# Halved filler matmuls, earlier weight copies and fetches, and casts moved out of the expert blocks

## The diff under test

Fillers: project and values are cut in two halves; the second runs two units after the first, with the rotation of the projection before it. ScalarE evicts a projection two units later, and VectorE does the fillers' work of a unit ahead of its quotients and masks. The last rotation of a step moves to unit 2 of the next. Expert blocks: the copies of a block go two to a slice (slices 3 to 7 instead of 3 to 10), the three fetches for the block after next are issued at slices 4, 5 and 7 instead of 6, 9 and slice 1 of the next block; add_rows goes from slice 3 to 2, the table's rows from 5 to 3. Between the stages: slice 7 is queued before scatter(2), and slice 8 only after the first tokens' gather. Casts: two in stage one, once x is loaded, and 40 in the attention steps; none in the expert blocks.

```diff
@@ -33,8 +33,7 @@
 NE = NB * NS
 ROW = 6144
 NCS = 6
-CAST_AT = [0, 5, 10, 15, 20, 25, 30, 36]
-CAST_IN = {1: 36, 4: 37, 7: 38, 10: 39, 13: 40, 16: 41}
+CAST_AT = [2, 8, 14, 20, 26, 32, 37, 42]
 ER = 2176
 SKIP = 1.0e6
 WBASE = 16512
@@ -468,6 +468,7 @@
                 weights(1)
                 value_weights(1)
                 g.dma_start(rwS[:], rw_d[:, :, :]).then_inc(S["rw_in"], 16)
+                g.wait_ge(S["x7"], 64)
                 for n in range(CAST_AT[0]):
                     cast(n)
 
@@ -502,12 +503,9 @@
                     residual(T)
                 scatter(1)
                 g.wait_ge(S["av"], 640)
-                for s in range(5, 7):
+                for s in range(5, 8):
                     first(s, PA[s])
                 scatter(2)
-                g.wait_ge(S["x2_st"], 32)
-                for s in range(7, 9):
-                    first(s, PA[s])
                 scatter(3)
 
                 def rows_of(b):
@@ -562,15 +560,18 @@
 
                 g.wait_ge(S["sorted"], 1)
                 g.wait_ge(S["scat"], 16 * 32)
-                for b in range(3):
-                    rows_of(b)
+                rows_of(0)
                 for i in range(4):
                     g.wait_ge(S[f"hst{i}"], 64)
                 tokens(0)
-                tokens(1)
+                g.wait_ge(S["x2_st"], 32)
+                first(8, PA[8])
                 g.wait_ge(S["wmm"], 32)
                 first(9, PA[9])
                 first(10, PA[10])
+                rows_of(1)
+                rows_of(2)
+                tokens(1)
                 for i in range(4):
                     g.wait_ge(S[f"xo{i}"], 64)
                 for s in range(3):
@@ -579,19 +580,15 @@
                     for s in range(NS):
 
                         g.wait_ge(S["dmm"], NS * b + s + 1)
-                        if s == 7 and b in CAST_IN:
-                            cast(CAST_IN[b])
                         if s == 0 and b + 2 < NB:
                             tokens(b + 2)
-                        if s == 1 and 1 <= b < NB - 1:
-                            ahead(b + 1, 2)
-                        if s == 3 and b:
+                        if s == 2 and b:
                             add_rows(b - 1)
                         if s in (4, 6, 8, 10) and s - 1 < 3 + NCS and b + 1 < NB:
                             pair(b + 1, s - 1)
-                        if s in (6, 9) and b + 2 < NB:
-                            ahead(b + 2, s // 3 - 2)
-                        if s == 5 and b + 3 < NB:
+                        if s in (4, 5, 7) and b + 2 < NB:
+                            ahead(b + 2, (s - 3) // 2)
+                        if s == 3 and b + 3 < NB:
                             rows_of(b + 3)
                         if s >= 3 + NCS and b + 1 < NB:
                             single(b + 1, s)
@@ -603,16 +600,16 @@
                 bT = [psA[i][:, :].bitcast(BF16) for i in range(2)]
                 bF = [psF[i][:, :].bitcast(BF16) for i in range(2)]
 
-                def project(hp, n):
+                def project(hp, n, part):
 
                     g = 12 * hp + n
                     kind, c = KQ[n]
-                    if n == 0:
+                    if n == 0 and part == 0:
                         p.wait_ge(S[f"wkq{hp % 2}"], 32 * (hp // 2 + 1))
-                    if g:
+                    if g and part == 0:
                         p.wait_ge(S["kev"], g)
                     t0 = 512 * c if kind == "k" else 1024 * c
-                    for dt in range(DT):
+                    for dt in range(4 * part, 4 * part + 4):
                         if kind == "q":
                             lhsT = wq[hp % 2][:, dt, :]
                         elif c % 2:
@@ -620,7 +617,8 @@
                         else:
                             lhsT = wk[hp % 2][:, dt, 0:128]
                         ins = p.matmul(psF[0][:, :], lhsT, lnT[:, dt, t0:t0 + 512], start=(dt == 0), stop=(dt == DT - 1))
-                    ins.then_inc(S["kmm"], 1)
+                    if part:
+                        ins.then_inc(S["kmm"], 1)
 
                 def turn(hp, n):
 
@@ -630,18 +628,18 @@
                         p.wait_ge(S["f1_out"], f1.n)
                     p.matmul(psF[1][:, :], perm_m, kb[:, g % 2, :], start=True, stop=True).then_inc(S["pmm"], f1.up())
 
-                def values(q, m):
-
-                    if m == 0:
+                def values(q, m, t):
+
+                    if m == 0 and t == 0:
                         p.wait_ge(S[f"wv{q % 2}"], 16 * (q // 2 + 1))
-                    if f1.n:
+                    if f1.n and t == 0:
                         p.wait_ge(S["f1_out"], f1.n)
-                    for t in range(2):
-                        for dt in range(DT):
-                            ins = p.matmul(psF[1][:, 256 * t:256 * t + 256],
-                                           lnT[:, dt, 128 * (2 * m + t):128 * (2 * m + t) + 128], wv[q % 2][:, dt, :],
-                                           start=(dt == 0), stop=(dt == DT - 1))
-                    ins.then_inc(S["vmm"], f1.up())
+                    for dt in range(DT):
+                        ins = p.matmul(psF[1][:, 256 * t:256 * t + 256],
+                                       lnT[:, dt, 128 * (2 * m + t):128 * (2 * m + t) + 128], wv[q % 2][:, dt, :],
+                                       start=(dt == 0), stop=(dt == DT - 1))
+                    if t:
+                        ins.then_inc(S["vmm"], f1.up())
 
                 def tokens_turned(tt):
 
@@ -659,18 +657,22 @@
                 for c in range(8):
                     n0 = kq(c)
                     p.wait_ge(S["ln_T"], 4 * c + 4)
-                    project(0, n0)
+                    for part in range(2):
+                        project(0, n0, part)
                     if c < 7:
                         tokens_turned(4 * c + 4)
-                    values(0, 2 * c)
+                    for t in range(2):
+                        values(0, 2 * c, t)
                     if c < 7:
                         tokens_turned(4 * c + 5)
                     turn(0, n0)
                     if c < 7:
                         tokens_turned(4 * c + 6)
                     if c % 2 == 0:
-                        project(0, n0 + 1)
-                    values(0, 2 * c + 1)
+                        for part in range(2):
+                            project(0, n0 + 1, part)
+                    for t in range(2):
+                        values(0, 2 * c + 1, t)
                     if c < 7:
                         tokens_turned(4 * c + 7)
                     if c % 2 == 0:
@@ -725,18 +727,22 @@
                         gu = SU * k + u
                         scores(gu)
                         if u in A_AT:
-                            n = A_AT[u]
+                            project(k + 1, A_AT[u], 0)
+                        if u - 2 in A_AT:
+                            n = A_AT[u - 2]
                             if n:
                                 turn(k + 1, n - 1)
-                            project(k + 1, n)
+                            elif k:
+                                turn(k, 11)
+                            project(k + 1, n, 1)
                         if u in B_AT and k < 6:
-                            values(k // 2 + 1, 8 * (k % 2) + B_AT[u])
+                            values(k // 2 + 1, 8 * (k % 2) + B_AT[u], 0)
+                        if u - 2 in B_AT and k < 6:
+                            values(k // 2 + 1, 8 * (k % 2) + B_AT[u - 2], 1)
                         if gu >= LAG:
                             products(gu - LAG)
-                        if u == SU - 1:
-                            turn(k + 1, 11)
-                            if k % 2:
-                                v_done = f1.n - 1
+                        if u == SU - 3 and k % 2:
+                            v_done = f1.n
 
                 def output(j, q):
 
@@ -793,6 +799,8 @@
                     gu = 7 * SU + u
                     if u < SU:
                         scores(gu)
+                    if u == 2:
+                        turn(7, 11)
                     if u in X_AT:
                         rows_turned(*X_AT[u])
                     if u in W_AT:
@@ -953,8 +961,8 @@
                 for k in range(7):
                     for u in range(SU):
                         exponentials(SU * k + u)
-                        if u in A_AT:
-                            evict(k + 1, A_AT[u])
+                        if u - 2 in A_AT:
+                            evict(k + 1, A_AT[u - 2])
                 for u in range(UL):
                     if u < SU:
                         exponentials(7 * SU + u)
@@ -1125,16 +1133,16 @@
                 for k in range(7):
                     for u in range(SU):
                         gu = SU * k + u
+                        if u - 3 in B_AT and k < 6:
+                            values(k // 2 + 1, 8 * (k % 2) + B_AT[u - 3])
```

(19 more changed lines are left out.)

## What the kernel has to compute

```python
qkv = layernorm(x) @ w_qkv.T + b_qkv                 # 16 heads of 64
q, k = apply_rope(q), apply_rope(k)                  # rotary tables
attn = softmax(causal(q @ k.T / sqrt(64)))
x = x + (attn @ v) @ w_out.T + b_out
h = layernorm(x)
w, idx = top_k(softmax(h @ router_w), 2)             # of 8 experts
w = w / sum(w)
x = x + sum_k w_k * (silu(h @ gate[idx_k]) * (h @ up[idx_k])) @ down[idx_k]
```

## Where the time went without the edit

| | before |
|---|---|
| median of 3 runs | 2645.14 us (2641.11 to 2652.97) |
| the profiled execution's own time | 2636.48 us |
| its span, slowest core (all: 2557.1 to 2634.9) | 2634.9 us |
| TensorE matmul busy | 2132.0 us (81%) |
| VectorE busy | 1254.6 us (48%) |
| ScalarE busy | 857.9 us (33%) |
| GpSimd busy | 577.4 us (22%) |
| mean granted TensorE clock, slowest core | 0.931 |

### Profiler output for the unedited kernel

One profiled execution on the slowest core, in us unless ns is written; L12 is line 12 of the kernel. 1 busy time (PEld: TensorE's weight loads), 2 busy tenths in 40 slices (PEclk: granted clock), 3 DMA queues, 4 the chain that ended last, 5 costly groups with the idle time before them and its releaser, 6 DMA issues.

```text
span 2634.9 us, 43140 instructions; the slowest of 8 cores (2557.1 to 2634.9 us)
## 1 busy us (share of the span) xinstructions
PE 2132.0 (81%) x12823; PEld 1008.5 (38%) x12823; DVE 1254.6 (48%) x2873; ACT 857.9 (33%) x1268; POOL 577.4 (22%) x552
## 2 busy tenths in 40 slices
PE   2678787887878776652996969979879889898998
PEld 1444333333334332221442424434434444443443
DVE  3645646565555656554342424424334334343442
ACT  3656575666656664321110101101111111111111
POOL 1010000000000002323342323424323333332331
PEclk9999999999999988776998989989999999999999
DMA  7668859595969959547379393692772938476111
GB/s 190 195 96 129 121 101 141 100 139 101 141 93 143 139 111 201 162 104 124 69 121 228 61 228 65 105 244 32 120 209 33 228 77 184 125 138 175 25 25 25
DMA packets 108876, 332.44 MB, mean 126 GB/s; under 512 B 46496, under 2 KB 54304, under 8 KB 99936
## 3 DMA queue, kind: packets, MB, share of 16 engines
q0 software_dynamic: 76480, 245.09, 53.8%
q1 hardware_dynamic: 32176, 84.58, 11.3%
HBM read 1216.05 MB, written 103.72 MB: 501 GB/s over the span
## 4 chain that ended last, share of the span: by engine, by line
PE 53%; DMA 17%; DVE 12%; ACT 8%; issue 7%; DVEq 1%; another core or an unknown queue 1%; POOL 0%; SPq 0%; ACTq 0%; POOLq 0%
PE psA L834 22%; DMA W<-wf,wixf 14%; PE psS L861 11%; PE psF L622 6%; ACT pS L918 5%; DVE rec L1081 3%; PE psF L641 3%; PE psA L717 3%; PE psF L756 2%; PE psS L694 2%; DMA W<-wbs,wix 2%; ACT kb L910 2%; PE psF L846 1%; DVE tp L1022 1%; PE psF L631 1%
## 5 line engine op out<-in xcount | busy, mean ns | idle before, releaser
L834 PE MATMUL psA<-W,xT 128*128 128x512 bf16 x3432 | 846.1, 391 | 119.3 <-DMA W<-wbs,wix 76.5
L918 ACT ACTIVATE pS<-psS 128x1024 bf16<-128x1024 f32 (+3 forms) x640 | 538.7, 899 | 255.7 <-PE psS L696 236.8
L985 ACT ACTIVATE tg<-psA 128x256 f32<-128x256 f32 x429 | 164.4, 383 | 1236.2 <-PE psA L834 1180.0
L834 PEld LDWEIGHTS psA<-W,xT 128*128 128x128 bf16 x3432 | 341.0, 100 | 556.7 <-issue 178.9
L1370 DVE TENSOR_TENSOR act<-tg,psA 128x256 bf16<-128x256 f32 x429 | 180.6, 421 | 665.4 <-ACT tg L985 609.8
L861 PE MATMUL psS<-W,actT 128*128 128x512 bf16 x1716 | 452.6, 387 | 0.0
L717 PE MATMUL psA<-pS,vS 64*128 64x512 bf16 (+3 forms) x2560 | 361.5, 363 | 34.5 <-DVE ts L1074 29.3
L1355 DVE COPY W<-W 128x2048 bf16<-128x2048 bf16 x342 | 233.0, 692 | 156.7 <-DMA W<-wf,wixf 155.9
L694 PE MATMUL psS<-qT,kT 64*128 64x512 bf16 (+3 forms) x640 | 228.8, 358 | 71.6 <-ACT pS L918 59.7
L696 PE MATMUL psS<-qT,kT 64*128 64x512 bf16 (+3 forms) x640 | 232.6, 364 | 0.0
L861 PEld LDWEIGHTS psS<-W,actT 128*128 128x128 bf16 x1716 | 153.0, 100 | 106.5 <-issue 8.8
(11 more groups left out here) (138 smaller groups left out, 1798.5 us busy)
## 6 DMA issues: line engine op xcount, KB each, us to landing
wbs<-wf POOLq DMA_DIRECT2D x42, 1536.0 KB
cs<-cossin SPq DMA_DIRECT2D x64, 512.0 KB, 15.4
W<-wf POOLq DMA_DIRECT2D x11, 1536.0 KB, 33.6
xin<-x SPq DMA_DIRECT2D x32, 512.0 KB, 5.8
xb<-x SPq DMA_DIRECT2D x16, 512.0 KB, 10.3
out<-x SPq DMA_DIRECT2D x16, 512.0 KB, 4.1
qT<-qT SPq DMA_DIRECT2D x64, 64.0 KB, 17.1
hToks<-hb SPq DMA_DIRECT2D x16, 256.0 KB
```

The costliest lines, as they stand in the source:

```text
L834: ins = p.matmul(psA[n % 2][:, :], xT[:, b % 2, dt, :], W(place, 512 * dt, 512), start=(dt == 0), stop=(dt == DT - 1))
L918: s.activation(pS[:, gu % NP, :, c0:512], psS[gu % 2][:, :].rearrange("p (a q) -> p a q", a=2)[:, :, c0:512], AF.Exp, scale=0.125).then_in ...
```

## Expected

It took TensorE's hand-over waits to limit the attention steps and DMA-fed weights the expert stage; 64 + 30 + 6 = 100 us, 2645 - 100 = 2545 us, range 2480 to 2615 us.

## Measured

New time over old: 0.9563, so faster.

The changed kernel takes 2532.95 us (median; range 2526.1 to 2537.09) against 2649.05 us for the kernel before: a ratio of 0.9563, 95% interval 0.9513 to 0.9612, or 103 to 129 us less. The profiled execution took 2537.09 us, with 2535.5 us on its slowest core.

A forecast was written before the change was run, and what follows sets the result against it.

The forecast's parts named there:

- Attention, 64 us forecast: Attention steps: halved fillers remove two thirds of TensorE's 95.5 us of waits for exponential and value eviction, about 64 us.
- The prediction's way to a slower kernel: Attention steps: full DMA queues delay tables and swaps, filler-first VectorE delays product-bank release; 2660 us, chance of slower 0.09.
- Casts in the steps: Attention steps: forty casts run there; at a DMA share of 0.99 TensorE keeps its 98.0 us, so the path bears them.
- Expert stage, 30 us forecast: Expert stage: earlier fetches and six casts fewer cut TensorE's 117.6 us weight wait by a quarter to a third, some 30 us.
- a little rise: Expert stage: the granted clock of 0.84 should rise a little; no time was given for it.
- perhaps 6 us: Between the stages: two weight slices no longer stand ahead of the last scatter, a gain of perhaps 6 us.

## Looking back

### Why the prediction was right, and where it was not

**The cause.** The change took 116 us (2649 to 2533 us; 103 to 129 by the interval), and most of that is the halving of the filler matmuls (the projections laid between scores and products) in the seven attention steps. The stages of the two profiled executions account for 99 us of it. With the halves alone the kernel took 2583 us instead of 2644 (ratio 0.9804), and the seven steps 754 instead of 816 us; in the changed kernel they take 756. The expert stage gave 34 us: the copies and fetches moved up alone 30, the casts moved out alone 19, less 15 that the new order of the queue at its start costs. That these sum to 34 in the means of the 8 cores is in part chance: on cores 0 to 5 the parts sum to 24 us where 36 are measured, so single parts are good to some 10 us.

**Total and range: held.** Forecast were 2545 us and 2480 to 2615; measured 2533. The forecast gain of 100 us is the 99 that the stages show; the rest of the 116 is not located.

**Attention, 64 us forecast: 60 measured, but by another sum, and so by luck.** The prediction took two thirds of the 95.5 us that TensorE waited for the exponential and for the value eviction, priced no wait that would grow, and held the matmuls to stay as they are. In fact nearly all of these waits went (on core 3, in the steps, 58.9 + 44.1 us to 4.8), and a wait that had been 16.8 us became 98.4: that for VectorE to release the two product banks. At the end of each run of products VectorE reads both banks in three operations of 0.69 us before TensorE may write them again. Timelines of one such switch, the kernel before and then the changed one (TensorE's fillers are lines 622 and 619, VectorE's three operations 1071 to 1074 and 1079 to 1082):

```profile
614.60 0.69 DVE L1071 COPY rec<-psA 128x512 f32<-128x512 f32 x1 [1.97 <-PE psA L717]
...
615.31 1.89 PE L622 MATMUL psF<-lnT,wq 128*128 128x512 bf16 x8
615.39 0.68 DVE L1073 TENSOR_TENSOR tv<-psA,rec 64x512 f32<-64x512 f32 x1
616.11 0.69 DVE L1074 TENSOR_TENSOR ts<-psA,rec 64x512 f32<-64x512 f32 x1
...
617.13 0.60 PE L717 MATMUL psA<-pS,vS 64*128 64x512 bf16 x4
```

```profile
570.52 0.69 DVE L1079 COPY rec<-psA 128x512 f32<-128x512 f32 x1
570.67 1.04 PE L619 MATMUL psF<-lnT,wq 128*128 128x512 bf16 x4
571.32 0.68 DVE L1081 TENSOR_TENSOR tv<-psA,rec 64x512 f32<-64x512 f32 x1
572.03 0.69 DVE L1082 TENSOR_TENSOR ts<-psA,rec 64x512 f32<-64x512 f32 x1
572.87 0.61 PE L719 MATMUL psA<-pS,vS 64*128 64x512 bf16 x4 [1.17 <-DVE ts L1082]
```

A whole filler (1.89 us) hid the release; half a one (1.04 us) leaves 1.17 us bare. Every switch falls on a unit where a filler starts, so the halving bared it each time. With the fillers left whole in those eight units, and halved elsewhere, the wait fell from 98 to 62 us and the steps from 756 to 733 us. Of the 62 us some 25 are VectorE's own work at the start of a step, where two switches lie four units apart; in the kernel before TensorE stood at the same place for the value eviction instead. The Trainium skill (Perfetto Trace Analysis, section Matmuls) advises that independent groups rotate through different PSUM banks, so that the evacuation of one overlaps the next group's matmuls. The runs of products here have no second pair of banks to turn to, and the trace agrees in that TensorE waited 98.4 us for the release.

These waits don't make up the 60 us alone. On core 3 TensorE's idle time in the steps fell by 42.5 us, and its busy time, with the same 4895 matmuls, by 17.7 us (columns: stretch, length, TensorE busy, weight load, VectorE, ScalarE, GpSimd, granted clock, DMA share, GB/s; before, changed):

```profile
159.40:975.30 815.90, 665.28 (x4895) 310.64 (x4894) 471.23 (x956) 528.72 (x649) 33.66 (x49) 0.96 0.81 121
156.30:912.00 755.70, 647.61 (x4895) 279.94 (x4894) 468.95 (x956) 528.88 (x650) 36.72 (x53) 0.96 0.96 139
```

In the kernel before 12 of the 84 projections took 2.6 to 3.6 us instead of 1.89, and 11 of the 12 came right behind a wait of 1.3 to 2.8 us for the value eviction:

```profile
284.86 0.58 PE L631 MATMUL psF<-kb,matsS 128*128 128x512 bf16 x1 [2.61 <-DVE vS L1046]
285.24 3.62 PE L622 MATMUL psF<-lnT,wq 128*128 128x512 bf16 x8
```

The granted clock from 285 to 289 us was 0.50, the lower of its two levels (1.2 GHz). These 12 cost 18.0 us over their usual time; in the changed kernel ten halves ran long, by 6.6 us in all. So the wait for the value eviction was paid twice, once as idle time and once as slow matmuls, and its end gave some 11 us that the prediction had at nothing.

**VectorE's order: not the danger that was named.** The prediction's way to a slower kernel had fillers first on VectorE delaying the release. With the halves but the old order the steps took 764 us instead of 754 and the release wait was 95 instead of 98 us: fillers first gained some 10 us, on every core.

**Casts in the steps: the path bore them, as forecast.** With the casts alone moved the steps took 817.0 instead of 815.9 us at a DMA share of 0.89; in the changed kernel the share is 0.96, the median landing of a rotary table (core 3) went from 15.4 to 18.3 us, and the steps (755.8 us) are as long as with the halves and the old casts (754.4). The Trainium skill (DMA: Bandwidth & Descriptors, section Issuing engines are not separate DMA queues) says that transfers of all issuing engines share the same 16 DMA engines and interleave; the later landing of SyncE's tables beside GpSimd's casts agrees (15.4, 16.8 and 18.3 us at a share of 0.81, 0.89 and 0.96), and on core 3 no operation of the changed kernel waited for a table.

**Expert stage, 30 us forecast: 34 measured, as 30 + 19 - 15.** The prediction took a quarter to a third of TensorE's waits for weights, 117.6 us; they fell by 27%, to 85.9. But with copies and fetches alone they fell by 6.6 us only. What the moved copies and fetches freed first was VectorE, whose wait for weights at the copies fell from 156 to 47 us: TensorE had paid for that as a wait for actT, its transposed input of the down projection, which VectorE makes (18.1 to 2.9 us). That step of the mechanism was missing. In the changed kernel on the same core (3), where the stage shortened by 44 us, it is made up of about 31.7 us of waits for weights, 18.1 of waits for actT and 12.1 less of busy time (the granted clock went from 0.95 to 0.96; a little rise had been forecast), less 16.7 us of a new wait for tokens.

**Between the stages, "perhaps 6 us": the step that failed.** The first gate_up does start 6.2 us sooner after the last scores, because no weight slices are queued just ahead of the last scatter any more (two had been; GpSimd's wait for the scatters to land fell from 11.1 to 3.2 us). But the same edit put slices 8, 9 and 10 into the queue where 9 and 10 had been, and ahead of the second block's table rows and tokens: GpSimd then waits 29 us for those rows, TensorE 16.7 us for the tokens, and from the first gate_up to the turning of the fourth block's tokens it takes 94.2 us instead of 79.1. The move costs about 9 us on balance. With the tokens put ahead of the slices again TensorE stood 14.1 us for VectorE's first copies instead, and 91.0 us passed; so the tokens' place is worth 3 us of the 15, and the rest most likely goes with three slices queued where two had been. The start's new order was not run alone on the kernel before; its price is the difference between kernels that have it and kernels that haven't (78.8 us with the old start and the new blocks).

### What to carry to other kernels

Cut a filler where an engine runs dry behind it, but keep it whole where it hides another engine's hand-over: read for each wait what had covered it before, and what that other engine still has to do at that point. When transfers are reordered, follow the queue one block past the point that gains, for what was moved back has a deadline too. An engine that waits for a transfer ahead of work for the bottleneck passes that wait on under another name.

### What the runs showed of the hardware that was not expected

A core whose DMA engines were 0.96 busy for 756 us, with 40 casts of fp32 to bf16 in flight two at a time, lost nothing measurable in its matmuls against the same steps at a share of 0.88 (TensorE busy 647.6 and 649.0 us). In the kernel before, nine of the eleven waits of TensorE for the value eviction of 2.4 us and more were followed by a projection of 3.1 to 3.6 us instead of 1.89, two of the six of about 1.3 us, and none of the thirteen of about 0.6 us (core 3); the one stretch that was read had a granted clock of 0.50.

And moving six casts out of the expert blocks gave 8.8 us on six of the cores and 50 us on cores 6 and 7 (1303 to 1253 us of expert stage) in the profiled executions, 17.5 and 44 us of span over all of them. On core 6 TensorE's wait for the bf16 slices fell from 36.9 to 9.4 us. Why those two gained so much is open; they differ in the tokens that they route, and no run separated that.
